# A state-space stage's heads: squares summed ahead of their products, decays clamped on another engine

## The diff under test

The slots are unrolled in the program where they were loops. Beside that:

- The decay arguments leave GpSimd. VectorE takes `min(cum[l], cum[m])` for the two diagonal blocks of each sequence in one instruction of 512 elements per head; ScalarE takes the exponentials with `-cum[m]` as bias, six instructions of 128 columns in place of one of 768.
- The squares stay on ScalarE, but GpSimd adds those of the four heads of a step (three additions), and TensorE takes the column sums once a step (four products) in place of once a head (sixteen).
- The output products of head k move from slot k to slot k+1; `h` gets four buffers.
- Variance and output additions on VectorE move from the slot of a step's first head to that of its second, ahead of the convolution; GpSimd's root moves along and stands first in its slot. The scaling of `w_out` on GpSimd moves to the middle of the group before.

```diff
-            body(Step(g2, pg, NP // 2 - 1, 0), Step(g2, pg, NP // 2 - 1, 1), after)
-
-    with eng.Fori(0, GH // 2 - 1) as g2:
-        groups(g2, False)
-    groups(GH // 2 - 1, True)
+    def __init__(self, n):
+        self.n = n
+        self.g, self.p = divmod(n, NP)
+        self.g2, self.pg = divmod(self.g, 2)
+
+def head_slots(first, last, body):
+
+    for k in range(first, len(STEPS) * HG + last):
+        body(k)
+def at_head(h):
+
+    return (STEPS[h // HG], h % HG, h) if 0 <= h < len(STEPS) * HG else None
...
         decay = [sb(f"decay{i}", [P, 2, TRI]) for i in range(HG)]
...
-        hh = [sb(f"h{i}", [P, 2 * S]) for i in range(2)]
+        hh = [sb(f"h{i}", [P, 2 * S]) for i in range(HG)]
         sq = [sb(f"sq{i}", [P, 2 * S]) for i in range(2)]
+        sqs = [sb(f"sqs{i}", [P, 2 * S]) for i in range(2)]
         var = sb("var", [P, TW])
...
         finished = sem("finished")
         squared = sem("squared")
+        totalled = sem("totalled")
+        pooled = sem("pooled")
         outed = sem("outed")
         vared = sem("vared")
         rooted = sem("rooted")
         added = sem("added")
...
+            def group(s):
+                pg = s.pg
+                pool.wait_ge(loaded[pg], (s.g2 + 1) * 64)
                 pool.tensor_tensor(dskip[pg][:], dskip[pg][:], halves[:], ALU.mult)
                 pool.tensor_tensor(w_out[pg][:], w_out[pg][:], par[pg][:, :, CK + 1:CK + 2].to_broadcast([P, HG, E]),
-            def argue(s, j, h):
-
-                pool.wait_ge(cums[s.vb], (s.g * (NP // 2) + s.two + 1) * 16)
-                pool.wait_ge(picked, LEAD + s.n + 1)
-                for u in range(2):
-                    pool.tensor_scalar(decay[j][:, u, 0:S], cumb[s.vb][:, j, u, :], sel[s.vb][:, u * TPB, 1, j:j + 1], 0.0,
-                                       ALU.subtract, ALU.min)
-                    ins = pool.tensor_scalar(decay[j][:, u, S:TRI], cumb[s.vb][:, j, u, P:S], sel[s.vb][:, u * TPB + 1, 1, j:j + 1], 0.0,
-                                             ALU.subtract, ALU.min)
-                ins.then_inc(argued, 1)
-
             def match(s, j, h):
 
-                pool.wait_ge(scanned, LEAD + h - 1)
-                pool.wait_ge(decayed, LEAD + h + 1)
-                cbj = cb[:, bass.ds(s.p * GH + j, 1), :, :].rearrange("p a u l -> p (a u) l")
+                after(pool, scanned, h - 1)
+                pool.wait_ge(decayed, h + 1)
+                cbj = cb[:, s.p * GH + j, :, :]
                 pool.tensor_tensor(mix[j % 2][:], decay[j][:], cbj, ALU.mult).then_inc(matched, 1)
 
+            def total(s, j, h):
+                if j:
+                    pool.drain()
+                    pool.wait_ge(squared, h + 1)
+                    pool.tensor_tensor(sqs[s.vb][:], sqs[s.vb][:], sq[j % 2][:], ALU.add).then_inc(totalled, 1)
+
             def root(s):
-                pool.wait_ge(vared, LEAD + s.n + 1)
-                pool.wait_ge(added, LEAD + s.n)
+                pool.wait_ge(vared, s.n + 1)
+                after(pool, added, s.n)
                 pool.tensor_tensor(rstd[:], var[:], r.mhalf[:, 0:TW], ALU.pow).then_inc(rooted, 1)
 
+            def body(k):
+                if k % HG == 1 and k > HG:
+                    root(STEPS[k // HG - 1])
+                slot(((2, match), (-1, total)), k)
+                if k % (HG * NP) == HG * NP // 2 and k // HG + NP // 2 < len(STEPS):
+                    group(STEPS[k // HG + NP // 2])
+
+            group(STEPS[0])
+            head_slots(-2, 1, body)
+            root(STEPS[-1])
 
...
             def scan(s, j, h):
-                pe.wait_ge(weighed, LEAD + h + 1)
-                pe.wait_ge(matched, LEAD + h + 1)
-
-                pe.wait_ge(finished, LEAD + h)
+                pe.wait_ge(weighed, h + 1)
+                pe.wait_ge(matched, h + 1)
+
+                after(pe, finished, h)
                 for u in range(2):
                     pe.matmul(py[:, u, :], xt[j % 2][:, u * TPB, :], mix[j % 2][:, u, 0:S], start=True, stop=False)
                     mm = pe.matmul(py[:, u, P:S], xt[j % 2][:, u * TPB + 1, :], mix[j % 2][:, u, S:TRI], start=False, stop=True)
                 mm.then_inc(scanned, 1)
 
             def turn(s, j, h):
...
             def out(s, j, h):
-                pe.wait_ge(finished, LEAD + h + 1)
-                pe.wait_ge(squared, LEAD + h + 1)
+                pe.wait_ge(finished, h + 1)
                 if j == 0:
 
-                    pe.wait_ge(added, LEAD + s.n)
-                    pe.wait_ge(scaled, LEAD + s.g + 1)
+                    after(pe, added, s.n)
+                    pe.wait_ge(scaled, s.g + 1)
                 for t in range(TW):
 
-                    pe.matmul(po[t // TPB][:, t % TPB, :], hh[j % 2][:, t * P:(t + 1) * P], w_out[s.pg][:, j, :],
-                              start=(j == 0 and t % TPB == 0), stop=(j == HG - 1), skip_group_check=True)
-                    mm = pe.matmul(pss[:, t:t + 1], sq[j % 2][:, t * P:(t + 1) * P], r.ones[:, 0:1],
-                                   start=(j == 0 and t == 0), stop=(j == HG - 1), skip_group_check=True)
+                    mm = pe.matmul(po[t // TPB][:, t % TPB, :], hh[j][:, t * P:(t + 1) * P], w_out[s.pg][:, j, :],
+                                   start=(j == 0 and t % TPB == 0), stop=(j == HG - 1), skip_group_check=True)
                 mm.then_inc(outed, 1)
-
-            parts = ((3, project), (1, scan), (2, turn), (0, out))
+
+            parts = ((3, project), (1, scan), (2, turn), (-1, out))
...
             def decays(s, j, h):
-                act.wait_ge(argued, LEAD + h + 1)
-                act.activation(decay[j][:], decay[j][:], ACT.Exp).then_inc(decayed, 1)
+                act.wait_ge(argued, h + 1)
+                for u in range(2):
+                    act.activation(decay[j][:, u, P:S], cumb[s.vb][:, j, u, P:S], ACT.Exp, bias=less[s.vb][:, u * TPB, j:j + 1])
+                    for b in range(TPB):
+                        own = decay[j][:, u, 2 * b * P:(2 * b + 1) * P]
+                        ins = act.activation(own, own, ACT.Exp, bias=less[s.vb][:, u * TPB + b, j:j + 1])
+                ins.then_inc(decayed, 1)
 
             def square(s, j, h):
-                act.wait_ge(finished, LEAD + h + 1)
-
-                act.wait_ge(outed, LEAD + h - 1)
-                act.activation(sq[j % 2][:], hh[j % 2][:], ACT.Square).then_inc(squared, 1)
+                act.wait_ge(finished, h + 1)
+                if j == 0:
+
+                    after(act, pooled, s.n - 1)
+                    act.activation(sqs[s.vb][:], hh[j][:], ACT.Square).then_inc(squared, 1)
+                else:
+                    after(act, totalled, s.n * (HG - 1) + (0, 0, -1, 1)[j])
+                    act.activation(sq[j % 2][:], hh[j][:], ACT.Square).then_inc(squared, 1)
...
 
             parts = ((2, decays), (0, square), (3, activate), (2, weigh), (3, tanh))
...
             def select(s):
-                for t in range(TW):
-                    ins = dve.tensor_copy(sel[s.vb][:, t, :, :],
-                                          dtc[:, bass.ds(s.p * TW + t, 1), :].rearrange("p a (c h) -> p (a c) h", c=2)[:, :, bass.ds((s.g * 2 + half) * HG, HG)])
+                at = (s.g * 2 + half) * HG
+                rows = dtc[:, s.p * TW:(s.p + 1) * TW, :].rearrange("p t (c h) -> p t c h", c=2)[:, :, :, at:at + HG]
+                dve.tensor_scalar(less[s.vb][:], rows[:, :, 1, :], -1.0, None, ALU.mult)
+                ins = dve.tensor_copy(sel[s.vb][:], rows)
                 ins.then_inc(picked, 1)
...
+            def argue(s, j, h):
+
+                dve.wait_ge(cums[s.vb], (s.g * (NP // 2) + s.two + 1) * 16)
+                after(dve, matched, h - HG + 1)
+                own = decay[j][:].rearrange("p u (b l) -> p u b l", l=P)[:, :, 0:3:2, :]
+                cum = cumb[s.vb][:, j, :, :].rearrange("p u (b l) -> p u b l", l=P)
+                lim = sel[s.vb][:, :, 1, j].rearrange("p (u b) -> p u b", b=TPB)[:, :, :, None].to_broadcast([P, 2, TPB, P])
+                dve.tensor_tensor(own, cum, lim, ALU.min).then_inc(argued, 1)
+
             def finish(s, j, h):
                 if j == 0:
-                    dve.wait_ge(scaled, LEAD + s.g + 1)
-                dve.wait_ge(scanned, LEAD + h + 1)
+                    dve.wait_ge(scaled, s.g + 1)
+                dve.wait_ge(scanned, h + 1)
                 dve.scalar_tensor_tensor(out=y[:], in0=xs[j][:], scalar=dskip[s.pg][:, j:j + 1], in1=py[:].rearrange("p u l -> p (u l)"),
-                dve.tensor_tensor(hh[j % 2][:], y[:], gate[j][:], ALU.mult).then_inc(finished, 1)
+                after(dve, outed, h - HG + 1)
+                dve.tensor_tensor(hh[j][:], y[:], gate[j][:], ALU.mult).then_inc(finished, 1)
 
             def variance(s):
-                dve.wait_ge(outed, LEAD + (s.n + 1) * HG)
-                dve.wait_ge(rooted, LEAD + s.n)
+                dve.wait_ge(pooled, s.n + 1)
+                after(dve, rooted, s.n)
```

(122 more changed lines are left out.)

40 lines of the change are left out of this document (13 added, 27 removed).

## The program it belongs to

```python
# h: head, l/m: row in a sequence, cum: running sum of A*dt over a sequence
px, pz = w_x[h] @ x, w_z[h] @ x                      # conv input and gate input
xs = silu(conv4(px) + bias); gate = silu(pz)
mix[m, l] = exp(min(cum[l] - cum[m], 0)) * (C[l] . B[m]) * (m <= l)
y = (dt * xs) @ mix + D * xs
h_ = y * gate
# per group of 4 heads:
var = mean(h_ * h_) over the group's 512 channels
x += rsqrt(var + eps) * sum over the 4 heads of (norm_w * h_) @ w_out
```

## Baseline

| | before |
|---|---|
| time, median of 3 runs | 3306.71 us (3302.7 to 3316.15) |
| profiled execution, its own time | 3299.21 us |
| span of the profiled execution | 3297.4 us |
| mean granted TensorE clock | 0.860 |
| busy: TensorE matmul | 2619.4 us, 79% |
| busy: VectorE | 1809.8 us, 55% |
| busy: ScalarE | 1525.4 us, 46% |
| busy: GpSimd | 1227.2 us, 37% |
| first and last `px` matmul | 148.8 and 1260.0 us |

### Profiler output for the unedited kernel

One profiled execution on the slowest core, in us unless ns is written; L12 is line 12 of the kernel. 1 busy time (PEld: TensorE's weight loads), 2 busy tenths in 40 slices (PEclk: granted clock), 3 DMA queues, 4 the chain that ended last, 5 costly groups with the idle time before them and its releaser, 6 DMA issues. The chain is left out here.

```text
span 3297.4 us, 47157 instructions
## 1 busy us (share of the span) xinstructions
PE 2619.4 (79%) x13661; PEld 1670.5 (51%) x13663; DVE 1809.8 (55%) x3839; ACT 1525.4 (46%) x2975; POOL 1227.2 (37%) x1164
## 2 busy tenths in 40 slices
PE   4799999987999996577777937878557749698884
PEld 2467777744777775344444523333244414365552
DVE  4666666674666664788882146776223342133234
ACT  3555555564555552588891114655235410233321
POOL 0477777635777773000000020000000027344443
PEclk8999999998999997666657957999679868799997
DMA  1121211002221210740000000000000024587885
GB/s 61 52 52 33 59 48 36 14 14 58 58 52 33 58 26 26 250 136 1 1 1 31 0 18 1 1 1 1 23 0 0 0 81 158 129 177 172 175 172 126
DMA packets 127073, 192.74 MB, mean 58 GB/s; under 512 B 17552, under 2 KB 88208, under 8 KB 125584
## 3 DMA queue, kind: packets, MB, share of 16 engines
q1 hardware_dynamic: 83696, 134.71, 14.5%
q0 software_dynamic: 23616, 33.24, 5.8%
q10 hardware_dynamic: 19584, 22.57, 2.5%
HBM read 123.23 MB, written 67.25 MB: 58 GB/s over the span
## 5 line engine op out<-in xcount | busy, mean ns | idle before, releaser
L234 DVE SCALAR_TENSOR_TENSOR h_pre<-h_px,h_par,h_pre 128x510 f32<-128x510 f32 (+2 forms) x384 | 286.5, 746 | 269.1 <-ACT h_pre L695 249.2
L658 PE MATMUL h_po<-h_wo,h_h 128*128 128x256 f32 x1024 | 328.2, 411 | 0.0
L580 POOL TENSOR_SCALAR h_decay<-h_cumb,h_sel 128x256 f32<-128x256 f32 x256 | 290.9, 1136 | 25.2 <-DMA h_cumb<-cum_rows 25.2
L591 POOL TENSOR_TENSOR h_mix<-h_decay,cb 128x768 f32<-128x768 f32 x128 | 232.8, 1819 | 165.0 <-ACT h_decay L681 165.0
L2890 POOL DMA_INDIRECT moe_sums<-ex_y,ex_sidx x132 | 204.8, 1552 | 234.7 <-DVE ex_y L3069 216.6
L622 PE MATMUL h_px<-x_cols,h_w 128*128 128x512 f32 x512 | 254.4, 620 | 25.3 <-DMA h_d<-d_skip 25.3
L849 POOL TENSOR_TENSOR norm_rstd<-norm_mv,mhalf 128x4 f32<-128x4 f32 x24 | 28.3, 1178 | 605.3 <-DVE norm_mv L832 605.3
L627 PE MATMUL h_pz<-x_cols,h_w 128*128 128x512 f32 x512 | 242.5, 596 | 5.6 <-DVE h_gate L748 5.6
L707 ACT ACTIVATE h_xt<-h_pxt,h_sel 128x128 f32<-128x128 f32 x512 | 145.9, 368 | 151.9 <-PE h_pxt L646 151.9
L2942 PE MATMUL ex_pg<-ex_w,ex_xT 128*128 x528 | 194.7, 492 | 25.6 <-ACT ex_xT L2998 10.5
L660 PEld LDWEIGHTS h_pss<-ones,h_sq 128*128 128x128 f32 x1024 | 194.6, 190 | 26.3
(11 more groups left out here) (389 smaller groups left out, 5809.6 us busy)
## 6 DMA issues: line engine op xcount, KB each, us to landing
h_cumb<-cum_rows SPq DMA_DIRECT2D x32, 1024.0 KB, 8.6
moe_tiles<-blank SPq DMA_DIRECT2D x4, 6642.0 KB, 44.2
ex_w<-moe_w SPq DMA_DIRECT2D x64, 352.0 KB
ex_xg<-moe_tiles ACTq DMA_DIRECT2D x136, 162.0 KB, 2.6
ex_wd<-moe_wd SPq DMA_DIRECT2D x64, 176.0 KB
h_w<-w_xg SPq DMA_DIRECT2D x8, 1024.0 KB, 10.5
moe_sums<-blank SPq DMA_DIRECT2D x2, 2176.0 KB, 26.6
h_wo<-w_out SPq DMA_DIRECT2D x8, 512.0 KB, 10.3
```

Of the source, the lines that this page charges most:

```text
L234: ins = dve.scalar_tensor_tensor(out=out[:, :, back:S], in0=src[:, :, 0:S - back], scalar=par[:, at + CK - 1 - back:at + CK - back], in1=o ...
L580: pool.tensor_scalar(decay[j][:, u, 0:S], cumb[s.vb][:, j, u, :], sel[s.vb][:, u * TPB, 1, j:j + 1], 0.0, ALU.subtract, ALU.min)
L591: pool.tensor_tensor(mix[j % 2][:], decay[j][:], cbj, ALU.mult).then_inc(matched, 1)
L658: pe.matmul(po[t // TPB][:, t % TPB, :], hh[j % 2][:, t * P:(t + 1) * P], w_out[s.pg][:, j, :], start=(j == 0 and t % TPB == 0), stop=(j = ...
```

## Measured

New time over old: 0.9737, so faster.

The changed kernel takes 3222.99 us (median of 4 runs, 3216.19 to 3229.2) against 3310.07 us for the kernel before (4 runs, 3302.7 to 3316.15): a ratio of 0.9737, 95% interval 0.9707 to 0.9768. That is 87 us or 2.6% less; forecast were 3233 us, with a range of 3205 to 3285.

The account below looks back on a forecast made before the run. TensorE was taken to bound the heads at 7.8 us each; twelve fewer square products a step at 0.22 us save 84 us over 32 steps, less 5 to 15 us of losses, giving 3233 us, range 3205 to 3285.

Parts of the forecast that it names:

- That TensorE bounds the heads: In the heads, TensorE was taken as busy for all 220 of 220 us at full clock, 7.8 us a head.
- The price of a square product, 0.22 us: On TensorE, output plus square product take 0.65 us, the output product 0.43; twelve fewer a step save 84 us.
- That unrolling changes nothing: Unrolled head slots should change nothing, since TensorE had no gap at a loop's end.
- That the later output products only add slack: Moving the output products later was to add only slack, with no gain in time counted for it.
- The loads of the others: Per head, VectorE about 6.1 us busy, ScalarE 5.2, GpSimd 3.3, all under TensorE's 7.15 us; none becomes the bound.
- 5 to 15 us of loss at the steps' second slots and the ends: Taken off the gain for variance and additions delaying the convolution about 1 us, and for the ends of both halves.
- That VectorE, at 92% of a slot with its gaps (83% busy as measured), has room: VectorE, some 6.5 us a head with gaps, was called tight under 7.15 us, but its waits leave room.
- The fear that the prediction named: VectorE holds up `px` and `pz`, TensorE idles: 8.0 us a head, 26 us more, 3333 us; slower had chance 0.09.
- The prediction's 1.7 us for the six: ScalarE's six short activations a head were put at about 1.7 us, from four taking 1.14 us.

## Review

### Why the prediction was right

The change made the kernel 87 us faster, 3222.99 us against 3310.07, and the main cause is that TensorE takes four column-sum products of squares a step in place of sixteen. With the sixteen put back alone the kernel took 3305.15 us, so they are 82 of the 87 us. The forecast was 3233 us by this mechanism; its steps one by one:

- **That TensorE bounds the heads.** Right. In 220 us from the middle of the heads the changed kernel still shows TensorE busy for 220 us at full clock, and every change of its stream came back as time: with the sixteen square products a step put back, the time was 3305.15 us against 3222.99; with the remaining four in bf16, 3201.87 us.
- **The price of a square product, 0.22 us, read from two neighbouring product pairs (0.65 us) less the output product (0.43 us), and 84 us for twelve fewer in each of 32 steps.** Right. Putting the twelve back lengthened the time from the first to the last projection by 82.9 us, 0.216 us each, and the time to the stage's last addition to the rows by 85.3 us, 0.222 us each.
- **That unrolling changes nothing.** Right: the kernel before, unrolled only, has a ratio of 1.0007 (0.9993 to 1.0021).
- **That the later output products only add slack.** Right that they bring no time; that the slack is of use was not seen. With the output products, the variance, the root and the output additions put back into their old slots the changed kernel took 3225.23 us, and from first to last projection 1020.0 us, as in the new order; to the last addition to the rows it took 3 us less.
- **The loads of the others: VectorE 6.1 us, ScalarE 5.2, GpSimd 3.3 a head.** Measured 5.9, 5.2 and 3.3.
- **5 to 15 us of loss at the steps' second slots and the ends.** Wrong, and it is why 3233 was forecast and not 3223. Once the stream runs, a step's second slot takes 6.99 us, 0.08 us over a plain one, and with the square products put back every slot takes 7.80 us as before. At the ends there is a gain: in the changed kernel with the square products put back, the stretch from first to last projection took 1102.9 us against 1111.2 before. About half of these 8 us only lie elsewhere, since one head's output products more now stand behind the last projection; from the first projection to the last addition to the rows it was 1127.5 us against 1131.4, 4 us less. In whole times that is within the noise (ratio to before 0.9972 to 1.0004). The waits of TensorE over both halves (us in total, times, longest) of the kernel before and of the changed one:

```profile
PE h_px L622 <- DMA h_d<-d_skip: 25.3, 2, 12.7
...
PE h_py L637 <- DVE h_h L766: 7.1, 2, 3.6
PE h_pz L627 <- DVE h_gate L748: 5.6, 4, 1.8
```
```profile
PE h_px L600 <- DMA h_d<-d_skip: 21.6, 2, 10.9
...
PE h_pz L605 <- DVE h_gate L714: 9.9, 6, 2.8
```

  The scan's two waits for a finished head, once in each half, are gone (7.1 us), and the waits for a gate have grown by 4.3 us. The granted clock between 166 and 186 us, around the first of these waits, was 0.91 and 0.92 in the kernel before (10 us each) and 1.00 in the changed one. What the scan waited for is seen in the timeline of the kernel before: VectorE's first finish needs the scaled `w_out`, and GpSimd scaled it only behind the first decay arguments and products.

```profile
170.96 1.91 POOL L572 TENSOR_TENSOR h_wo<-h_wo,h_par 128x1024 f32<-128x1024 f32 x1
172.91 0.75 DVE L761 SCALAR_TENSOR_TENSOR h_y<-h_xs,h_d,h_py 128x512 f32<-128x512 f32 x1 [3.94 <-POOL h_wo L572]
```

  The changed kernel scales the first `w_out` ahead of all of GpSimd's other work. The kernel that was only unrolled still has these waits (8.9 us). No run undid the scaling alone, so this is read from the waits and not shown by an experiment; how much of the 4 us it accounts for stays open.
- **That VectorE, at 92% of a slot with its gaps (83% busy as measured), has room.** It held as the kernel stands, and by less than it sounds. One more operation of 0.74 us a head, of the convolution taps' form, cost 24 us (3246.76 us). One of 0.68 us cost 116 us (3339.31 us): it took the clamp, the `min` of the decay arguments that is now VectorE's, a second time, and so pushed the clamp into the time of GpSimd's product. The fear that the prediction named, VectorE holding up TensorE, was the right rival, but its sum of busy times has no term for the stretching.
- **What the prediction left out: that only with the clamp moved to VectorE do the squares pay in full.** It counted the move only as load. With the decay arguments left on GpSimd beside the additions of squares, the kernel took 3344.95 us, slower than before; with the additions first 3351.95 us; with the additions first and the arguments one slot earlier 3265.28 us. Taking the arguments a slot earlier gave back 87 us, and 42 us against the changed kernel stayed, with GpSimd busy 98% of the time and stretched operations on it and on VectorE.

### What to carry to other kernels

Where one engine is busy the whole stretch, read the price of each kind of its instructions from start to start of its neighbours, in the place where they stand; that price times the count is the gain, provided that each engine which takes over work keeps its latest wait covered. Check a take-over by more than the sum of busy times: an engine whose sum comes near the slot (GpSimd with 6.9 us of 7.13, VectorE with 6.6) pays for the order of its queue, here a 1 us wait for another engine in most slots, and for operations of two engines that lengthen each other. A product taken only for a column sum can go in bf16 where the sum allows it: here at 0.11 us in place of 0.22 between other products, and at 0.03 us in a row.

### What the runs showed of the hardware

- VectorE and GpSimd hold each other up where VectorE reads both inputs from SBUF: the clamp took 684 ns on average in the changed kernel, where the two rarely meet, and up to 2.3 us beside GpSimd's product, and the product 1816 ns there and 2152 on average with the clamp computed twice. VectorE's taps, which read one input from PSUM, never took more than 752 ns in any run. The Trainium skill says so on its page "SBUF — State Buffer" (section "Who interferes with whom"): a VectorE instruction with two SBUF inputs contends with a GpSimd instruction that reads SBUF. It calls the port pair that the two share an exclusive lock. These traces agree, with a clamp that started at 419.60 us beside a product, and ended at 421.90 us, 0.55 us behind it.
- A column-sum product in f32 costs TensorE 0.22 us between output products and 0.20 us in a row; in bf16 0.11 us between output products and 0.03 us in a row. Its weight load shows as two records of 190 ns in f32 and one of 97 ns in bf16. The Trainium skill, "TensorE: Matmul & The Clock Gate" (section "LDWEIGHTS (loading the stationary operand)"), puts a load of 128 columns at 128 / 1.2 = 107 ns whatever the rows; the eight f32 loads in a row agree, at 0.81 / 8 = 0.10 us each. The four bf16 loads in a row do not follow it: they took 0.10 us together, 0.03 us each from start to start of their products.
- ScalarE's bias form on 128 columns took 404 ns each, but two in a row 0.69 us and six 1.86 us (422.63 to 424.49 in the changed kernel): neighbouring activations overlap, so six means of 404 ns overstate them. The prediction's 1.7 us for the six was 0.16 us too little.
